# Expanding the heads of an attention batch in six transfers instead of twelve, with a new order on every engine

## The diff under test

1. `expand` issues six transfers of all sixteen heads instead of twelve of eight heads. One semaphore (`heads_expanded`) takes the place of two, so `max_scores` waits for the whole batch at unit 0, and no longer at unit 5. The start of the kernel does the same (`expand_first_queries`, `expand_first_keys`: three and two transfers instead of six and five).
2. `load_max_rows` issues two transfers of two rows each instead of four of one row.
3. The order in `first`, `step` and `last` of all five engines is another, and the steps of POOL, DVE and ACT are cut at other places of the same stream of work. A few waits are kept or dropped in the loop where the new order requires or implies them.

The amount of arithmetic is the same. The core of the diff:

```diff
 def load_xa(it, o):
-    if it.static:
-        sp.wait_ge(s_xhat, it.done(o - RING))
-    sp.wait_ge(s_xa, it.done(o - 1, 16))
+    used, landed = it.done(o - RING), it.done(o - 1, 16)
+    sp.wait_ge(s_xhat, used)
+    alone(sp, "sp")
+    sp.wait_ge(s_xa, landed)
...
 def expand(it, o):
...
-    for half in range(HALVES):
-        if half == 0:
-            sp.wait_ge(s_q_stored, it.done(o, 16))
-        else:
-            sp.wait_ge(s_expand[1], it.done(o - 1, EXPAND))
-        for turn in range(PARTS):
-            a, n = turn * PART_ROWS, PART_ROWS + (MAX_PARTS if turn == PARTS - 1 else 0)
-            sp.dma_start(of_half(qx[r][a:a + n, :, :], half), of_half(q[0:n, :, :], half)).then_inc(s_expand[half], 16)
-        if half == 0:
-            sp.wait_ge(s_stored, it.done(o, STORES))
-        for turn in range(PARTS):
-            a = turn * PART_ROWS
-            sp.dma_start(of_half(kx[r][a:a + PART_ROWS, :, :], half),
-                         of_half(k[turn * HD:turn * HD + PART_ROWS, :, :], half)).then_inc(s_expand[half], 16)
+    sp.wait_ge(s_q_stored, q_stored)
+    for turn in range(PARTS):
+        a, n = turn * PART_ROWS, PART_ROWS + (MAX_PARTS if turn == PARTS - 1 else 0)
+        sp.dma_start(qx[r][a:a + n, :, :], q[0:n, :, :]).then_inc(s_expand, 16)
+    sp.wait_ge(s_stored, k_stored)
+    for turn in range(PARTS):
+        a = turn * PART_ROWS
+        sp.dma_start(kx[r][a:a + PART_ROWS, :, :], k[turn * HD:turn * HD + PART_ROWS, :, :]).then_inc(s_expand, 16)
...
 def load_max_rows(it, o):
     sp.wait_ge(s_mT, it.done(o))
-    n = HALVES * PAIRS * BLOCKS
+    n = MAX_PARTS * HALVES * PAIRS * BLOCKS
     for which in range(2):
-        for part in range(MAX_PARTS):
-            at = (which * MAX_PARTS + part) * n
-            sp.dma_start(qx[it.ring(o)][SPLIT_ROWS + part:SPLIT_ROWS + part + 1, which * HALF:(which + 1) * HALF, :],
-                         mT[at:at + n, :]).then_inc(s_mrow, 16)
+        sp.dma_start(qx[it.ring(o)][SPLIT_ROWS:SPLIT_ROWS + MAX_PARTS, which * HALF:(which + 1) * HALF, :],
+                     mT[which * n:(which + 1) * n, :]).then_inc(s_mrow, 16)
...
 def step(it):                      # SP
     if it.runs(-7):
         store_y(it, -7)
+    if it.runs(4):
+        load_xa(it, 4)
     if it.runs(1):
         store_parts(it, 1)
     if it.runs(-1):
         load_max_rows(it, -1)
-    if it.runs(-3):
-        load_xr(it, -3)
-    if it.runs(4):
-        load_xa(it, 4)
     if it.runs(1):
         expand(it, 1)
+    if it.runs(-2):
+        load_xr(it, -2)
...
 def max_scores(it, o, unit):       # PE
...
-    if kind == 0 and unit < MAX_UNITS - 1:
-        pe.wait_ge(s_expand[half], it.done(o, EXPAND))
+    if unit == 0:
+        pe.wait_ge(s_expand, it.done(o, EXPAND))
...
 def step(it):                      # PE
     if it.runs(-1):
         pv(it, -1, 1)
+    if it.runs(0):
+        scores(it, 0, 0)
+    if it.runs(1):
+        max_scores(it, 1, 7)
+    if it.runs(0):
+        scores(it, 0, 1)
...
```

More of the change, by code:

```diff
@@ L330, in store_first_queries, with expand_first_queries @@
                     .then_inc(s_q_stored, 16)
[L332 to L336, removed]
+            def expand_first_queries():
+                sp.wait_ge(s_zero, 33)
+                sp.wait_ge(s_slot[0], 2)
+                sp.wait_ge(s_q_stored, 16)
                 q = q_rows[0].rearrange("(r h) s -> r h s", h=HEADS)
@@ L488, in normalize_x @@
             def normalize_x(it, o):
+                pool.wait_ge(s_rs, turns(it, o))
                 if it.static:
-                    pool.wait_ge(s_rs, turns(it, o))
                     pool.wait_ge(s_xT, it.done(o - 1))
+                if not it.static:
+                    alone(pool, "pool")
                 normalize(xhat, xa[it.ring(o)], it.parity(o), 0, s_xhat)
@@ L635, in store_first_keys, with expand_first_keys @@
                                   parts[:, 0:n, 1, :]).then_inc(s_stored, 16)
-            def expand_first_keys(half):
-                if half == 0:
-                    act.wait_ge(s_slot[0], 2)
-                    act.wait_ge(s_stored, STORES)
+            def expand_first_keys():
+                act.wait_ge(s_slot[0], 2)
+                act.wait_ge(s_stored, STORES)
                 k = k_rows[0].rearrange("(r h) s -> r h s", h=HEADS)
-                for turn in range(PARTS - (half == 0)):
+                for turn in range(PARTS - 1):
                     a = turn * PART_ROWS
-                    act.dma_start(of_half(kx[0][a:a + PART_ROWS, :, :], half), of_half(k[turn * HD:turn * HD + PART_ROWS, :, :], half))\
-                        .then_inc(s_expand[half], 16)
+                    act.dma_start(kx[0][a:a + PART_ROWS, :, :], k[turn * HD:turn * HD + PART_ROWS, :, :]).then_inc(s_expand, 16)
             def fill_queries(slot):
@@ L745, in first @@
                 exp(at, 2, 0)
+                exp(at, 2, 1)
+                copy_v(at, 5)
+                exp(at, 2, 2)
+                copy_attnT(at, 0)
+                exp(at, 2, 3)
+                exp(at, 2, 4)
+                copy_maxT(at, 3)
             def step(it):
@@ L1024, in first @@
                 stats_x(at, 3)
+                norm_aggregate(at, 3)
+                low_rank(1)
                 row_max(at, 0, 0)
@@ L1071, in step @@
                     scale_ff(it, -4)
+                if it.runs(4):
+                    stats_x(it, 4)
+                if it.runs(0):
+                    row_max(it, 0, 6)
+                if it.runs(2):
+                    second_rest(it, 2)
                 if it.runs(0):
@@ L1084, in step @@
                     residual(it, -3)
-                if it.runs(4):
-                    stats_x(it, 4)
                 if it.runs(1):
@@ L1090, in step @@
                     stats_z(it, -3)
-                if it.runs(1):
-                    row_max(it, 1, 3)
                 if it.runs(-4):
@@ L1279, in pv @@
                 pe.wait_ge(s_exp[half * KINDS + KINDS - 1], it.done(o))
+                if it.static and it.base + o == 0:
+                    pe.wait_ge(s_lowc, 6)
+                if it.static and half == 0:
+                    pe.wait_ge(s_vx, it.done(o))
                 if it.static:
-                    if it.base + o == 0:
-                        pe.wait_ge(s_lowc, 6)
-                    if half == 0:
-                        pe.wait_ge(s_vx, it.done(o))
                     pe.wait_ge(s_pvs[1 - half], it.done(o - 1 + half))
@@ L1306, in pv_transpose @@
             def pv_transpose(it, o, half):
-                if it.static:
+                if it.static or half == 1:
                     pe.wait_ge(s_pvs[half], it.done(o))
@@ L1576, in step @@
                     max_scores(it, 2, 5)
+                if it.runs(-2):
+                    bank_free(it, ((s_norm[1], -1),), ((s_z, -2),), ((s_norm[0], -1),), ((s_vx, 3),), ((s_f, -3),))
+                    feed_forward(it, -2)
                 if it.runs(4):
```

401 lines of the change are left out of this document (192 added, 209 removed).

## The computation

```
y    = layernorm(x) * ln_w + ln_b
q, k, v = y @ wq, y @ wk, y @ wv           # 16 heads of 8 columns
p    = softmax(causal(q @ k.T / sqrt(8)))  # 256 x 256 per head
x1   = layernorm(x + (p @ v) @ wo + x)
out  = layernorm(x1 + x1 @ W.T + b + x1 @ lora.T)
```

## Baseline

| | |
|---|---|
| median of 3 runs (lowest, highest) | 601.8 us (598.26, 603.31) |
| the profiled execution | 601.86 us, of which the span from first to last instruction is 599.8 us |
| busy: PE, PE weight loads, DVE, ACT, POOL | 79%, 64%, 60%, 49%, 37% of the span |
| granted TensorE clock, mean | 0.836 of full speed |
| DMA | 70.26 MB; the main queue's packets take 39.5% of the time of 16 DMA engines |

### Profiler output for the unedited kernel

The page is one execution under the profiler, slowest core; times in us unless marked ns, Lnnn a source line. Parts: engine busy times, 40 slices in busy tenths (PEclk is TensorE's granted clock), DMA queues, the critical chain, the costliest instruction groups (busy, mean ns, idle before and its releaser), DMA issues. The chain is left out here.

```text
span 599.8 us, 26116 instructions
## 1 busy us (share of the span) xinstructions
PE 471.4 (79%) x10929; PEld 381.9 (64%) x10929; DVE 356.9 (60%) x1021; ACT 293.9 (49%) x615; POOL 223.9 (37%) x361
## 2 busy tenths in 40 slices
PE   6897876889888777797766898877785987896793
PEld 3465665677767665676665686666674766774572
DVE  5376555667565656575644765466566656674543
ACT  2625454555455445365543654455544554562470
POOL 6643232442344343243432523334424333422144
PEclk9758888888687799797978977689978878896897
DMA  2544444444444344444434444443444444434210
GB/s 72 153 126 120 125 124 110 115 130 127 126 126 137 112 118 123 130 125 129 136 95 129 126 131 118 127 133 108 129 123 129 126 127 124 128 105 115 74 49 27
DMA packets 91422, 70.26 MB, mean 117 GB/s; under 512 B 14428, under 2 KB 72627, under 8 KB 91315
## 3 DMA queue, kind: packets, MB, share of 16 engines
q1 hardware_dynamic: 89766, 67.69, 39.5%
q10 hardware_dynamic: 1548, 0.95, 0.6%
HBM read 47.07 MB, written 21.00 MB: 113 GB/s over the span
## 5 line engine op out<-in xcount | busy, mean ns | idle before, releaser
L943 DVE TENSOR_REDUCE rowmax<-max_bank 128x2 f32<-128x512 f32 (+3 forms) x352 | 220.4, 639 | 179.8 <-PE max_bank L1249 177.7
L596 ACT ACTIVATE probs<-score_bank 128x512 f32<-128x512 f32 x320 | 182.0, 598 | 139.1 <-PE score_bank L1267 76.0
L1245 PE MATMUL max_bank<-kx,qx 74*64 74x192 bf16 (+2 forms) x1536 | 130.0, 246 | 60.5 <-DMA kx<-k_rows 59.7
L1267 PE MATMUL score_bank<-qx,kx 106*64 106x64 bf16 x2048 | 140.5, 210 | 33.8 <-DMA qx<-mT 33.8
L1245 PEld LDWEIGHTS max_bank<-kx,qx 74*64 74x64 bf16 x1536 | 87.6, 126 | 76.9 <-DMA kx<-k_rows 63.5
L1267 PEld LDWEIGHTS score_bank<-qx,kx 106*64 106x64 bf16 x2048 | 106.9, 123 | 45.8 <-DMA qx<-mT 39.2
L1249 PE MATMUL max_bank<-kx,qx 106*64 106x64 bf16 x2048 | 130.1, 209 | 0.0
L1272 PE MATMUL score_bank<-qx,kx 74*64 74x192 bf16 (+2 forms) x1536 | 122.5, 240 | 0.0
L1289 PE MATMUL pv_bank<-probs,v_ext 128*32 128x256 f32 (+3 forms) x2048 | 97.1, 337 | 13.5 <-issue 13.5
L1249 PEld LDWEIGHTS max_bank<-kx,qx 106*64 106x64 bf16 x2048 | 98.0, 123 | 3.2 <-issue 0.4
L1289 PEld LDWEIGHTS pv_bank<-probs,v_ext 128*32 128x32 f32 x2048 | 63.6, 121 | 46.1 <-issue 29.6
(11 more groups left out here) (99 smaller groups left out, 586.0 us busy)
## 6 DMA issues: line engine op xcount, KB each, us to landing
kx<-k_rows SPq DMA_DIRECT2D x187, 96.0 KB
qx<-q_rows SPq DMA_DIRECT2D x128, 96.0 KB
qx<-q_rows SPq DMA_DIRECT2D x64, 104.0 KB
q_rows<-parts SPq DMA_DIRECT2D x32, 192.0 KB, 2.3
k_rows<-parts SPq DMA_DIRECT2D x31, 192.0 KB, 2.5
xa<-in_x SPq DMA_DIRECT2D x32, 128.0 KB, 2.4
xr<-in_x SPq DMA_DIRECT2D x32, 128.0 KB, 2.3
out<-y SPq DMA_DIRECT2D x32, 128.0 KB, 2.0
```

The lines of the kernel that those rows point to most:

```text
L596: act.activation(probs[:, unit, :], score_bank[SCORE_BANK[unit]][:, :], ACT.Exp, scale=SCALE)\
L943: dve.tensor_reduce(to, b[:, 0:n * width].rearrange("p (w s) -> p w s", s=width), AX.X, ALU.max)\
L1245: pe.matmul(b[which * BLOCK:(which + 1) * BLOCK, at:at + width - BLOCK], q[0:SCORE_ROWS, h, s], k[0:SCORE_ROWS, h, 0:width - BLOCK], start ...
L1267: ins = pe.matmul(b[which * BLOCK:(which + 1) * BLOCK, at:at + BLOCK], k[0:DIAGONAL_ROWS, h, t], q[0:DIAGONAL_ROWS, h, t], start=True, sto ...
```

## Timing with the edit

New time over old: 0.878, so faster.

The changed kernel takes 528.68 us (median of 4 runs, 525.78 to 529.68); the kernel before took 602.4 us on the same chip (598.26 to 603.31). The ratio is 0.878, 95% interval 0.8725 to 0.8835. It is 74 us faster, and 59 us slower than forecast; the time lies 7 us above the range. The profiled execution took 527.96 us, its span is 526.1 us, and the mean granted TensorE clock 0.893 (0.836 before).

A forecast was written before the change was run, and what follows sets the result against it. SP's issuing of 22 transfers, 17.16 us a step, was taken as the bound. Start 37 + 31 steps of 12.2 (378) + loop turns 20 + buffer fills 2 + drain 29.6 = 467 us span, say 470 us; range 442 to 522.

The forecast's parts named there:

- what was removed: SP's issues: 12.9 of 17.16 us a step go, six of 0.4 and two of 0.8 come; SP's step becomes 8.3.
- Rival C: Issuing on SP costs by size: six issues at 1.6 us, steps of 15.5, 572 us or no gain; chance 0.08.
- one wait for all heads is hidden: PE's unit 0 waits for the whole expansion; its chain of 13.5 to 17.0 us fits within 17.1 us.
- rival B: The chain of the expansion bounds: 19 to 21 us, steps of 13.5 to 15, 509 to 556 us; chance 0.27.
- start and drain: Ends of the kernel: 37 us until the first row-max rows go out, 29.6 us after the last.
- the engines' own step: PE at 11.0 us and DVE at 10.6 bound a step: 12.2 us at 90% busy, ends 11.3 and 13.5.
- the turn of the loop: PE's 3.4 us wait before the product opening a step, plus half a slow stretch: four times 5.1, 20 us.
- the DMA engines are not the limit: DMA engines are busy 0.47 of their time while an expansion is issued, and reach 287 GB/s while the parts are stored.
- the sum's step of 12.2 us: Loop term of the forecast sum: 31 steps of 12.2 us, 378 us, from PE at 11.0 us and 90% busy.
- the signs given: SP gaps; PE's key and row-max waits 75 to under 15 us; clock above 0.93; PE 85 to 90%, DVE 85% busy.
- the row-max issues lie beside: In the expansion's chain, the row-max issues run beside the stores' 2.5 us landing and add no time.
- Rival D: Two-row loads of maxima crowd on few DMA engines and expansions queue behind: slower, near 690 us; chance 0.02.

The follow-up runs named there:

- e11: The changed kernel with a gap in the tiles, so each row of its six expansion transfers is two runs of 4 KB instead of one of 8; 519.77 us.
- e10: The changed kernel with a quarter of the expanded bytes from batch 4 on and the loop written out (output not the reference's); 424.64 us.
- e1: The changed kernel with each expansion transfer moving 4 of 16 heads from batch 4 on (output not the reference's); 453.52 us.
- e2: The changed kernel with the twenty steps of the hardware loop written out; 505.15 us, or 500.4 with slow executions left out.
- e8: The changed kernel with the row-max rows of a batch in four transfers of one row again; 553.55 us.
- e9: e1 with a second transfer beside each of the six, moving the other twelve heads into a tile that nobody reads; 489.3 us.
- e6: The changed kernel with eight semaphore instructions of SP behind each of the six transfers, issuing an expansion over 4.9 us instead of 2.4; 512.86 us.
- e4: The changed kernel with twelve expansion transfers, cut at head 8 (24 rows of 4 KB each); 490.58 us.
- e5: The changed kernel with twelve expansion transfers, cut at row 12 (12 rows of 8 KB each); 642.27 us.

## Afterwards

### Where the prediction was right, and where it failed

**Right: what was removed.** SP was the bound and is not any more. An issue of the new form costs 0.37 to 0.38 us (0.4 taken), and two of row maxima 1.16 (1.6 taken). It is not the bytes, as the prediction said: 0.36 us for 24 rows of 8 KB and 0.37 of 4 KB, 0.81 for 24 rows of two 4 KB runs in e11 (medians of a single issue). That the cut of the two sides is the reason is not shown, nor that it is the number of runs: a load of x, 128x2x128, takes 0.40. Rival C falls.

**Right: one wait for all heads is hidden.** 4.2 us of waits for keys. In a burst, with SP no longer pacing, the engines give 165 to 221 GB/s at a share of 0.85 to 0.99, between the 156 and the 287 of the forecast. The sign of rival B, a wait for keys in every step, is absent, though its price (509 to 556 us) contains the time: the same number by another mechanism, so luck.

**Right: start and drain; near: the engines' own step.** The start was 37.97 us (37 forecast), the drain 526.1 - 496.48 = 29.6 (29.6). PE and DVE without disturbance take 11.4 us (e10), at the lower end of the forecast 11.3 to 13.5 and 0.8 below the 12.2 in the sum.

**Mis-sized: the turn of the loop.** 5.1 us each, 20 in all, was taken from a wait of 3.4 us. By itself it is 7.2 (e1 against e10), 7.1 in the changed kernel (against e2), where the steps with a turn are some 9 us above the others.

**Failed: "the DMA engines are not the limit", and with it the sum's step of 12.2 us with no term for traffic.** The share of 0.47 was read under SP's pace and only as room for more bytes. The bytes fit, but in bursts at 0.6 to 1.0 what is issued behind them comes late, and so do PE's instructions. The missing term is 75 us (e1 to the change), more than the miss of 59, because another error hid part of it: the sum without traffic is 469, e1 stands at 453.5, 25 us less for 31 steps of 11.4 instead of 12.2 and 9 more for the four turns. So the steps, at 14.8, and with them the clock (0.893, above 0.93 expected) and PE's and DVE's busy shares (82% and 67%), fell short of the signs given, while the signs for SP and for the waits on keys and row maxima came true. The view before had a hint: waits of PE on nothing shown, at the turns alone, and a row of the page before, which the prediction did not read:

```profile
q8 instruction: 91, 1.49, 1.0%
```

**Failed: "the row-max issues lie beside" the landing of the stores.** SP waits 99 us for `mT` and 0.5 us for the stores to land (60 to 470 us): `mT` is the last of the two to come, so the row-max issues stand between `mT` and the expansion. Two of them instead of four are a gain of 21 us (e8), in a kernel that SP no longer bounds. Rival D, that two-row loads crowd, has nothing left for it. A slip beside it changes nothing: the four loads' 3.5 engine-us are a twentieth of the data of an expansion (4.1 us on 16 engines are 66 engine-us), not a quarter.

**What is shown and what is argued.** Shown: taking the traffic away takes the waits away (e1, e10); the waits called "issue" end 1.2 to 1.8 us after a packet of the instruction queue, all 195 of them; traffic whose data nobody reads costs 36 us (e9); a loop's turn costs 7 us with little traffic. Not shown: where a packet of instructions is held up. It takes 1.15 us itself in the changed kernel and 1.11 in e10 (medians), so it starts late rather than moves slowly; whether a DMA engine, a queue or the memory holds it back, no run tells. Open too: which property of the form costs. Spacing gives 16 us (e6), two runs of 4 KB with about that spacing 11 (e11), twelve transfers of 24 rows 38 (e4), and twelve of 12 rows lose 114 (e5); no single one of run length, number or pace orders these. What nearly orders all runs is the sum of PE's waits for instructions and for keys from 60 to 460 us: 0 in e10 (424.6 us), 18 in e1, 40 in e4, 51 in e11, 64 in the changed kernel, 87 in e5 (642.3 us). Above e10, each us of them costs 1.4 to 1.8 in the runs up to the changed kernel.

### What to carry to other kernels

When the issuing queue stops being the bound, the transfers come in bursts: look at what else rides on the DMA engines (small loads, stores, the instruction queue), at what is issued behind a burst and at its landing time, not at the mean share. Hold "issue" waits of the busiest engine against the ends of the packets of the instruction queues, and price a loop's turn by a run with little traffic and no loop. Before merging transfers, try them split again but cheap to issue: here twelve beat six by 38 us at the same price of an issue.

### What was not expected of the hardware

- Instructions are DMA traffic (95 packets of 16 KB), and PE waited for them up to 6.6 us at one place in the changed kernel, 9.2 in e5, in executions where they shared the engines with bursts.
- Twelve rows of 8 KB in a transfer cost far more than 24 rows of 8 KB or of 4 KB: the main queue's packets take 60.2% of a span of 644 us (e5), 53.4% of 526 (the change), 54.8% of 489 (e4), for the same 67.8 MB. An 8 KB packet took 0.93 us in e5 and 0.58 in the change, a 4 KB packet 0.27 in e4 (medians).
- Issuing a transfer did not cost by bytes: 24 runs of 8 or 4 KB 0.36 to 0.37 us, 48 runs of 4 KB 0.81. By what it does cost is open, since a load of x in 128x2x128 costs 0.40.
